# Feature products in two lanes of 64 rows, drains moved to other engines, and job bundles moved between the values and the second slot

## The diff under test

The contraction over the 192 features goes from two chunks of 96 rows to three chunks of 64. The transposed features lie twice 64 partitions high: the first 360 tokens in the lower lane, the other 360 in the upper, and each weight is loaded into both lanes. Products for the two halves of the tokens are issued alternately, one in each lane, into two banks. The transposes into these tiles become ordinary matmuls with the identity, one half each.

One count of free banks becomes one for each bank, so that more than one engine can drain. ScalarE takes the drains of the transposed features (nine a step), the drains of the first MLP product (twelve) and the copy of the output sums (twelve), in its stream among the exponentials. GpSimd takes the norms' arithmetic and the placing of the values. VectorE drains the output job with one operation and divides two slots later. The bundle of a pair of slots is issued after the values, ahead of the second slot. Some slots of jobs are moved, and the input tile shares its space with another, so that its load comes later in the step.

```diff
-HIDDEN_AT = dict(zip((18, 19, 20, 21, 24, 25, 26, 27, 32, 33, 34, 35), range(2 * FM)))
+HIDDEN_AT = {18: 0, 22: 1, 26: 2, 28: 3, 32: 4, 34: 5}
-QUERY_AT = {12: 0, 13: 1, 14: 2, 15: 3}
-KEY_AT = {22: 0, 23: 1, 28: 2, 29: 3}
+QUERY_AT = {12: 0, 16: 1}
+KEY_AT = {20: 0, 24: 1}
...
-        xT = sb("xT", [DM, MT, S])
-        featT = sb("featT", [DM, MT, S])
+        xT = sb("xT", [2 * LANE, DC, HALF])
+        featT = sb("featT", [2 * LANE, DC, HALF])
...
-        bank_free = sem("bank_free")
+        bank_free = [sem(f"bank_free{i}") for i in range(BANKS)]
...
+            def turn_features(name, n, src):
+                for c in range(DC):
+                    bank = take(name, n, c)
+                    for t in range(3):
+                        for half in range(2):
+                            last = mm(job_ps[half * LANE:(half + 1) * LANE, bank, t * P:(t + 1) * P],
+                                      src[:, half * 3 + t, c * LANE:(c + 1) * LANE], ident[0:P, 0:P])
+                    done.add(last)
+            def both_lanes(names, product, parts=1):
+                banks = [take(*name) for name in names]
+                for i in range(parts):
+                    for c in range(DC):
+                        for half in range(2):
+                            last = product(i, c, half, slice(half * LANE, (half + 1) * LANE), banks[half])
+                            if i == parts - 1 and c == DC - 1:
+                                done.add(last)
-            def mlp_in(ring, i):
-                m, half = divmod(i, 2)
-                bank = take(ring)
-                for k in range(MT):
-                    last = mm(job_ps[:, bank, 0:HALF], wi[:, k, m * 128:(m + 1) * 128],
-                              featT[:, k, half * HALF:(half + 1) * HALF], k == 0, k == 1)
-                last.then_inc(bank_full, 1)
+            def mlp_in(n, m):
+                both_lanes([("hid", n, 2 * m + half) for half in range(2)], lambda i, c, half, lane, bank: mm(
+                    job_ps[:, bank, 0:HALF], wi[lane, c, m * 128:(m + 1) * 128], featT[lane, c, :], c == 0, c == DC - 1))
...
                         if at == first and n * STEP_TILES + at:
                             values(*divmod(n * STEP_TILES + at - 2, STEP_TILES))
                             values(*divmod(n * STEP_TILES + at - 1, STEP_TILES))
-                    for at in (first, first + 1):
-                        ... the jobs of both slots
+                        if at == first:
+                            for i in (first, first + 1):
+                                ... the jobs of both slots
...
         @block.scalar
         def _(act):
+            def copy_turned(name, n, dst, scale=1.0, bias=0.0):
+                for c in range(DC):
+                    bank = full(act, name, n, c)
+                    nc.scalar.activation(dst[:, c, :], job_ps[:, bank, 0:HALF], ACT.Identity, ...
+            def take_hidden(n, i):
+                m, half = divmod(i, 2)
+                bank = full(act, "hid", n, i)
+                nc.scalar.activation(hid[:, m, half * HALF:(half + 1) * HALF], job_ps[:, bank, 0:HALF], ACT.Identity,
+                                     bias=bi_col[:, m:m + 1]).then_inc(bank_free[bank], 1)
...
+                        for pair in range(2):
+                            act.wait_ge(scores_ready, 2 * tile + pair + 1)
+                            ...
+                            nc.scalar.activation(prob[...], score_ps[...], ACT.Exp, ...).then_inc(exp_done, 1)
+                        if at == first and at % T == 0 and tile:
+                            copy_out(tile // T - 1)
+                        if at == first:
+                            for i in (first, first + 1):
+                                if n:
+                                    tail(n - 1, i)
+                                if n + 1 < STEPS and i == X_TURNED_AT:
+                                    copy_turned("x", n + 1, xT)
...
+            def norm_rows(stats_ready, normed, n):          # GpSimd
+                gp.wait_ge(stats_ready, T * (n + 1))
+                ...
+            def place_v(n, g):                              # GpSimd
+                ...
```

More of the change, by code:

```diff
@@ L362, in max_step @@
     return n + (at >= MAX_FROM)
[L365 to L376, removed]
@@ new lines, in tail_names, with job_names @@
+def tail_names(n, at):
+    names = [("ctx", n, c) for c in range(DC) if at == CTX_TURNED_AT]
+    names += [("proj", n, PROJ_AT[at], half) for half in range(2) if at in PROJ_AT]
+    names += [("mid", n, c) for c in range(DC) if at == MID_TURNED_AT]
+    names += [("hid", n, 2 * HIDDEN_AT[at] + half) for half in range(2) if at in HIDDEN_AT]
+    return names + [("mlp", n, MLP_OUT_AT[at]) for _ in range(at in MLP_OUT_AT)]
+def job_names():
+    for at in range(STEP_TILES):
+        yield from projection_names(0, at)
+    for at in range(MAX_FROM, STEP_TILES):
+        yield from (("max", 0, max_slot(at), lane) for lane in range(2))
+    for n in range(STEPS):
+        for first in range(0, STEP_TILES, 2):
+            if max_step(n, first) < STEPS:
+                yield from (("max", max_step(n, first), max_slot(first), lane) for lane in range(2))
+            for at in (first, first + 1):
+                if at in MAX_TURNED_AT:
+                    yield from (("turn", n, MAX_TURNED_AT[at], half) for half in range(2))
+                if at % T == 2 and n * STEP_SPANS + at // T:
+                    yield "out", n * STEP_SPANS + at // T - 1
+                if n:
+                    yield from tail_names(n - 1, at)
+                if n + 1 < STEPS:
+                    yield from projection_names(n + 1, at)
+            if max_step(n, first + 1) < STEPS:
+                yield from (("max", max_step(n, first + 1), max_slot(first + 1), lane) for lane in range(2))
+    yield "out", STEPS * STEP_SPANS - 1
+    for at in range(STEP_TILES):
+        yield from tail_names(STEPS - 1, at)
@@ L380 @@
+BANKS = 3
+JOB = {name: i for i, name in enumerate(job_names())}
+N_PROJ, N_MLP, N_NORM = 2 * 4 + 4, 2 * 4 + 6, 2
 N_STACK = 2 * 2 * len(Q_PARTS)
 N_MAX = 2 * PARTS
-def jobs_through(n, at):
-    return JOBS_THROUGH[n * STEP_TILES + at // 2 * 2 + 1]
+START_OPS = 5
 def layers(nc, w, parts_d, state_d):
@@ L581, in _ @@
                 load_c(g)
-            sp.wait_ge(bank_free, PRO_JOBS + BANK_CREDIT)
+            for i in range(4):
+                freed(sp, "c", 0, i)
             load_input(1)
@@ L594, in _ @@
                 load_max(n, 1)
[L595 to L601, removed]
+                if (n + 2) % B == 0 and n + 2 < STEPS:
+                    for t in range(T):
+                        freed(sp, "cv", n + 1, t)
+                    load_projection(layer_of(n + 2))
                 if n + 1 < STEPS:
@@ L615, in _ @@
                         load_c(g)
-                sp.wait_ge(bank_free, jobs_through(n, max(MLP_OUT_AT)) + BANK_CREDIT)
+                if n + 2 < STEPS:
+                    for i in range(4):
+                        freed(sp, "c", n + 1, i)
+                    if n + 2 >= B:
+                        sp.wait_ge(x_stored, 16 * (n + 2 - B + 1))
+                    load_input(n + 2)
+                if n:
+                    for t in range(T):
+                        freed(sp, "mlp", n - 1, t)
                 load_residual(n)
@@ L649, in settled @@
[L649 to L655, removed]
-                for k in range(MT):
-                    last = mm(job_ps[0:P, bank, 0:2 * D], xT[:, k, t * P:(t + 1) * P], wcv[:, k, :], k == 0, k == 1)
-                last.then_inc(bank_full, 1)
-            def project_t(ring, weights, i):
-                m, half = divmod(i, 2)
[L663 to L667, removed]
+            done = Tally(bank_full)
@@ new lines, in take @@
+            def take(*name):
+                i = JOB[name]
+                assert i >= done.count
+                if i >= BANKS:
+                    pe.wait_ge(bank_free[i % BANKS], i // BANKS)
+                return i % BANKS
+            def turn_features(name, n, src):
[6 more added lines that the diff above has]
+                    done.add(last)
@@ new lines, in turn_operand @@
+            def turn_operand(n, src):
+                for i in range(4):
+                    m, half = divmod(i, 2)
+                    bank = take("c", n, i)
+                    for t in range(3):
+                        last = nc.tensor.transpose(job_ps[0:DM, bank, t * P:(t + 1) * P],
+                                                   src[:, half * 3 + t, m * DM:(m + 1) * DM], ident[0:P, 0:P])
+                    done.add(last)
[3 more added lines that the diff above has]
+                    for c in range(DC):
+                        for half in range(2):
+                            last = product(i, c, half, slice(half * LANE, (half + 1) * LANE), banks[half])
+                            if i == parts - 1 and c == DC - 1:
+                                done.add(last)
```

(146 more changed lines are left out.)

465 lines of the change are left out of this document (183 added, 282 removed).

## The program it belongs to

```python
for i in range(L):                                   # 4 layers, 12 heads of 16, D = 192, F = 768
    q, k, v, c = (heads(x @ W[i] + b[i]) for W, b in (Wq, Wk, Wv, Wc))
    s1 = 1.0 - einsum('bhld,bhrd->bhlr', c, c) / denom + eye
    s2 = einsum('bhld,bhrd->bhlr', q, k) * scale
    p = 0.5 * softmax(s1) + 0.5 * softmax(s2)
    ctx = einsum('bhlr,bhrd->bhld', p, v)
    attn_out = layer_norm(ctx @ Wo[i] + bo[i] + x, g1[i], b1[i])
    h = gelu(attn_out @ Wi[i] + bi[i], approximate=False)
    x = layer_norm(h @ Wo2[i] + bo2[i] + attn_out, g2[i], b2[i])
```

## Where the time went without the edit

| what | value |
|---|---|
| median of 3 runs | 6750.79 us (6736.48 to 6785.5) |
| the profiled execution: its own time, its span | 6735.64 us, 6733.9 us |
| TensorE busy (matmuls) | 6015.3 us (89%) |
| VectorE busy | 4669.1 us (69%) |
| ScalarE busy | 3529.6 us (52%) |
| GpSimd busy | 1527.3 us (23%) |
| mean granted TensorE clock | 0.963 |

### One profiled run, no edit

How to read it: one execution, slowest core, us unless ns; L and a number is a source line. 1 busy time by engine, 2 the same in 40 slices (tenths; PEclk the granted TensorE clock), 3 DMA queues, 4 the chain that set the end, 5 groups by cost and what they waited for, 6 DMA issues and landing times. The chain is left out here.

```text
span 6733.9 us, 111808 instructions
## 1 busy us (share of the span) xinstructions
PE 6015.3 (89%) x43101; PEld 3267.7 (49%) x43101; DVE 4669.1 (69%) x10951; ACT 3529.6 (52%) x4744; POOL 1527.3 (23%) x647
## 2 busy tenths in 40 slices
PE   0499999999999999999999999999999999998798
PEld 0244554445545455445545555555444555554466
DVE  7677777777777777777767777777777777775444
ACT  0165555555556555555555666555555556566010
POOL 3212222122222222222222222222122222221100
PEclk9899999999999999999999999999999999999667
DMA  3533223233333322333333332223333333321111
GB/s 114 121 67 70 48 50 68 64 69 66 71 75 71 62 53 54 66 70 69 67 75 70 65 71 58 56 59 67 64 78 64 71 67 67 71 52 23 32 30 33
DMA packets 205104, 432.48 MB, mean 64 GB/s; under 512 B 54077, under 2 KB 74757, under 8 KB 204469
## 3 DMA queue, kind: packets, MB, share of 16 engines
q1 hardware_dynamic: 201525, 419.29, 29.6%
q0 software_dynamic: 3072, 6.30, 0.3%
HBM read 284.18 MB, written 139.02 MB: 63 GB/s over the span
## 5 line engine op out<-in xcount | busy, mean ns | idle before, releaser
L871 ACT ACTIVATE la_prob<-la_score 120x720 f32<-120x720 f32 x4608 | 3280.8, 771 | 2511.9 <-PE la_score L631 2503.8
L993 DVE TENSOR_REDUCE la_neg_max<-la_job 120x1 f32<-120x360 f32 (+1 forms) x4608 | 2211.8, 523 | 684.2 <-PE la_job L631 678.3
L631 PE MATMUL la_out<-la_prob,la_v_aug 120*32 120x360 f32 (+1 forms) x18432 | 1663.2, 479 | 0.6 <-ACT la_prob L871 0.6
L631 PE MATMUL la_score<-la_q_stack,la_k_stack 50*120 50x360 f32 x4608 | 929.4, 388 | 102.3 <-ACT la_prob L871 80.2
L631 PE MATMUL la_job<-la_k_stack,la_q_stack 48*120 48x360 f32 x4608 | 928.3, 342 | 65.6 <-DVE la_maxT L1011 25.8
L631 PE MATMUL la_score<-la_c_stack,la_d_stack 48*120 48x360 f32 x4608 | 945.8, 386 | 45.1 <-ACT la_prob L871 37.7
L631 PEld LDWEIGHTS la_out<-la_prob,la_v_aug 120*32 120x32 f32 (+1 forms) x18432 | 486.1, 110 | 660.1 <-issue 558.2
L631 PEld LDWEIGHTS la_score<-la_c_stack,la_d_stack 48*120 48x120 f32 x4608 | 447.8, 180 | 635.1 <-ACT la_prob L871 420.5
L631 PEld LDWEIGHTS la_score<-la_q_stack,la_k_stack 50*120 50x120 f32 x4608 | 428.7, 178 | 659.8 <-ACT la_prob L871 561.7
L1190 POOL TENSOR_TENSOR la_part<-la_opT,la_part 96x1440 fp32r<-96x1440 f32 x96 | 312.3, 3253 | 1897.0 <-DVE la_part L923 1897.0
L631 PEld LDWEIGHTS la_job<-la_k_stack,la_q_stack 48*120 48x120 f32 x4608 | 533.0, 181 | 168.6 <-DVE la_maxT L1011 45.3
(11 more groups left out here) (167 smaller groups left out, 5510.3 us busy)
## 6 DMA issues: line engine op xcount, KB each, us to landing
parts_scratch<-la_part SPq DMA_DIRECT2D x192, 540.0 KB, 5.5
la_q_stack<-parts_scratch SPq DMA_DIRECT2D x576, 90.0 KB, 3.3
la_k_stack<-parts_scratch SPq DMA_DIRECT2D x576, 90.0 KB, 4.0
la_c_stack<-parts_scratch SPq DMA_DIRECT2D x576, 90.0 KB, 4.6
la_d_stack<-parts_scratch SPq DMA_DIRECT2D x576, 90.0 KB, 5.2
la_x_in<-state_scratch SPq DMA_DIRECT2D x32, 540.0 KB, 4.6
la_resid<-state_scratch SPq DMA_DIRECT2D x32, 540.0 KB, 9.0
state_scratch<-la_x SPq DMA_DIRECT2D x32, 540.0 KB, 9.8
```

Source lines behind the costliest of these rows:

```text
L631: return nc.tensor.matmul(out, a, b, start=start, stop=stop)
L871: nc.scalar.activation(prob[:, at % 3, 2 * pair:2 * pair + 2, :], score_ps[0:P, 2 * pair:2 * pair + 2, 0:HALF], ACT.Exp, scale=-1.0 if at ...
L993: nc.vector.tensor_reduce(neg_max[:, g, half, at:at + 1], keys, AX.XY, ALU.max, negate=True).then_inc(bank_free, 1)
```

## Forecast, written ahead of the run

TensorE was taken to bound the layers, busy 936 of 1000 us. From 6751 us, minus 314 (lanes), minus 86 (bank waits), plus 179 (ScalarE drains), plus 10 (lost cover) gave 6540 us, 6370 to 6730 in 8 of 10 cases.

## Timing with the edit

Run time went up by 11.4%.

The changed kernel takes 7510.69 us (7497.08 to 7548.45), against 6743.64 us for the kernel before: a ratio of 1.1136, 95% interval 1.107 to 1.1201. It is slower by 767 us. The profiled execution has a span of 7515.4 us.

What follows compares the result with a forecast made beforehand.

Steps and rivals of the forecast that it cites:

- the cover that the second slot's exponentials lose: Score products two pairs on wait for delayed exponentials, which the moved bundle no longer covers: 10 us more.
- the waits for banks: Products waiting for VectorE's drains of maxima lose 129 us over 32 steps; two thirds expected back, 86 us.
- the lanes' gain: Feature products: three pairs of chunks replace four single chunks, saving a quarter if a pair takes one's time: 314 us.
- The drains on ScalarE: Twenty-one drains a step among the exponentials, 0.4 us each; two thirds counted as delay, 5.6 us a step or 179 us.
- The new shares of VectorE and GpSimd: Work newly given to VectorE and GpSimd lies off the path; no term in the sum.
- The transposes by ordinary matmuls: New transposes on TensorE counted as even, with no gain or loss in the sum.

## Afterwards

### Why the prediction was wrong

The prediction was 6540 us, a gain of about 210; the kernel took 7510.69 us, a loss of 767. Three steps failed: the cover that the second slot's exponentials lose, counted as 10 us (the main one); the waits for banks, counted as a gain; and the lanes' gain, counted in full.

**The main cause: the second slot's exponentials lost their cover.** TensorE may make the next scores only when the exponential of two score pairs earlier has freed the PSUM. Work that TensorE can do meanwhile covers this wait. Before, the first slot's exponentials ran behind the values and the second slot's behind the bundle of jobs. With the bundle ahead of the second slot, values and bundle both cover the first slot and nothing covers the second. The prediction named this and put 10 us on it. Putting the bundle back, alone, took the kernel from 7511 to 6866 us (644 of the 767 us), TensorE's idle time ahead of the score products from 16.5 to 4.7 us a step, and its matmul time from 179.1 to 168.2. Moving the bundle in the kernel before, with nothing else changed, took that one from 6747 to 7775 us in a single run, with 17.6 us a step of such idle time. Leaving the bundle in the new place and putting the values of one of the two older slots behind the second slot gave 6887 us. The clock fell too: the granted clock went from 0.99 to 0.96 with the change, and to between 0.91 and 0.94 where the bundle alone was moved; the value matmuls, the same in both kernels, took 54.0 us a step before and 59.5 after that move. How much of the loss is the clock's was not measured apart, and what lowers it stays open: with the values shared out it was 0.96 at 14.5 us a step of idle time, with the bundle put back 0.98 at 22.3. The Trainium skill's page "TensorE: Matmul & The Clock Gate" tells, under "A second HAM failure mode: psum-queue depth-cycling", of a bf16 kernel whose micro-idling between groups of matmuls makes the clock oscillate; the trace with the bundle alone moved agrees, as 10 of 500 stretches of 10 us stood at 0.50 and 318 at 1.00, but the two kernels just named show that more idle time need not go with a lower clock.

**The cover should have been costed per slot.** Two exponentials of 0.77 us are 1.54 us of ScalarE; behind the second slot stood only the rest of its own scores. In one pair of slots of the changed kernel the next first slot waits 0.53 us before its first score pair, and its second pair starts 0.66 us after the first instead of closing up. From 1000 to 6000 us score products waited 644 times for an exponential, 27 times a step and 0.53 us on average; before it was 163 times, 6 a step.

**The bank waits were forecast to shrink by 86 us, and they grew.** With the values between maxima and bundle, the job products that had waited for drains of maxima mostly no longer do, as forecast: 21 us from 1000 to 6000 us instead of 109, though 39 us of waits for another drain came in. But the products for the maxima themselves now wait 10.0 us a step against 2.0 before, 256 us over 32 steps. Those of the second slot wait for drains of the bundle that now stands just ahead of them, those of the next first slot for drains of the second slot's maxima (85.5 of 238.9 us), since no job stands between the two any more.

**The lanes' gain was mis-sized and then lost.** A pair of lanes was forecast to take the time of one chunk, 9.8 us a step less; the feature products fell from 39.5 to 32.2 us, 7.3 us less. What failed was the step from less matmul time to an earlier end. A pair of lanes needs two of the three banks at once, and fills both at the same moment. With the bundle put back, undoing the lanes too took the kernel from 6866 to 6633 us: 5.3 us a step more matmul time, 13.1 us less idle time. The Trainium skill's page "TensorEngine Tiling (Array Packing)", under "PSUM Bottleneck", says that tiling speeds up TensorE but not the evacuation of PSUM; the trace agrees, with waits of 0.51 and 0.42 us around products that had become 0.6 us shorter, while VectorE's drain of one half took 0.58 us with lanes and 0.59 without. What lanes cost while the bundle stands in its new place was not tried.

**The drains on ScalarE were forecast to cost 179 us.** That is 5.6 us a step by which they would delay exponentials and so TensorE. Taking the 21 drains a step back to VectorE gave 7447 instead of 7511 us in a single run, and with the bundle put back 6872 instead of 6866 us, no difference. A drain of 360 columns took 0.47 to 0.65 us instead of the estimated 0.4, but with the bundle behind both slots ScalarE had room for it.

**The new shares of VectorE and GpSimd were forecast to lie off the path.** In sum they cost nothing: the kernel with these, the counts for each bank, ScalarE's drains, the later load and the moved slots, without lanes or new place, took 6633 us, 0.9809 of the kernel before (0.9754 to 0.9864). Which of them made the gain was not run apart. One wait through GpSimd does lie on the path there, and the prediction had no term for it: TensorE waits 2.0 us a step for a bank that VectorE drains only after GpSimd's residual sum, which waits for its load; the kernel before has no such wait. The transposes by ordinary matmuls, counted as even, took 6.2 us a step against 5.9.

### What to carry to other kernels

In a loop where one engine feeds another through a small buffer, list for every wait which work stands behind it: moving a block to end one wait can strip another of its cover, and that costs in every turn. A saving on the busiest engine counts only if the buffers turn over as fast; if the faster form needs two of three banks at once, it may lose more in waits than it gains. When a change carries several parts, run them apart: here two parts hid the rest, which together were worth 1.9%.

### What the runs showed of the hardware

Plain f32 products run side by side in two lanes of 64 rows: twelve instructions of 64 rows took 2.08 us (first MLP product, changed kernel) where eight of 96 rows took 2.69 us (the same product, without lanes), 0.77 of the time where six pairs against eight say 0.75.

ScalarE drains a bank about as fast as VectorE: 128x360 with a bias took 558 ns on ScalarE in the changed kernel and 593 ns on VectorE in the kernel before.

Moving the bundle alone, in the kernel before, lowered the granted clock of whole thousands of us from 0.99 to between 0.91 and 0.94 in a single run, though no wait for an exponential was over 0.5 us and none for a drain over 1.2 us. Of 500 stretches of 10 us, 138 stood below 0.90 (18 in the kernel before), 10 of them at 0.50, the level of 1.2 GHz. In one place where it fell, to 0.73 from 4910 to 4920 us, TensorE had waited 1.97 us and soon after 0.48 us; the next value products took 2.63 us instead of 1.42.
